# Four in-place buffers and a folded bias in the first convolution of a graph network kernel

**Trace summary.** The page is one execution under the profiler, slowest core; times in us unless marked ns, Lnnn a source line. Parts: engine busy times, 40 slices in busy tenths (PEclk is TensorE's granted clock), DMA queues, the critical chain, the costliest instruction groups (busy, mean ns, idle before and its releaser), DMA issues.

```text
span 3294.6 us, 78637 instructions
## 1 busy us (share of the span) xinstructions
PE 3081.2 (94%) x23962; PEld 2977.4 (90%) x23963; DVE 2553.0 (77%) x8033; ACT 1722.4 (52%) x3532; POOL 2071.5 (63%) x2361
## 2 busy tenths in 40 slices
PE   0999999999997999999999971999999999999998
PEld 0999999999997999999999971899999899999997
DVE  5888778888874999999999986677776676766765
ACT  1888888888884666666666640232222232222222
POOL 3555566555554565555666521788887787777774
PEclk9999999999998999999999985999999999999999
DMA  3666666666665888888888860212222222222110
GB/s 104 166 181 184 184 183 185 185 185 185 184 171 157 238 238 235 236 234 238 236 238 239 238 162 12 42 41 43 45 42 43 43 51 50 45 47 48 42 39 15
DMA packets 471219, 447.55 MB, mean 136 GB/s; under 512 B 171791, under 2 KB 426262, under 8 KB 471169
## 3 DMA queue, kind: packets, MB, share of 16 engines
q1 hardware_dynamic: 342721, 259.26, 28.0%
q0 software_dynamic: 126048, 184.62, 22.9%
q10 hardware_dynamic: 2400, 3.15, 0.3%
HBM read 317.89 MB, written 130.78 MB: 136 GB/s over the span
## 4 chain that ended last, share of the span: by engine, by line
PE 77%; POOL 9%; issue 7%; DVE 4%; DMA 2%; ACT 0%; SPq 0%; POOLq 0%; DVEq 0%; ACTq 0%
PE ps L1279 15%; PE ps L1277 15%; PE ps L1278 15%; PE ps L1291 14%; PE ps L1284 6%; PE ps L1430 3%; PE ps L1429 3%; PE ps L1431 3%; POOL sb_X L385 3%; PE ps L1298 3%; POOL sb_SG L385 2%; POOL result L464 2%; POOL rest_rows L471 1%; DVE sb_G L934 1%; DVE sb_U L1027 1%
## 5 line engine op out<-in xcount | busy, mean ns | idle before, releaser
L661 DVE TENSOR_TENSOR sb_U<-ps,sb_U 128x500 fp32r<-128x500 f32 x800 | 502.7, 670 | 170.0 <-ACT sb_U L1100 168.4
L385 POOL DMA_INDIRECT sb_GB<-hidden,sb_idx x500 | 517.9, 1036 | 176.2 <-issue 176.2
L385 POOL DMA_INDIRECT sb_G<-in_x,sb_idx x500 | 513.5, 1027 | 176.1 <-issue 175.5
L1100 ACT ACTIVATE sb_U<-ps 128x500 fp32r<-128x500 f32 x800 | 437.3, 587 | 283.2 <-PE ps L1291 210.2
L1250 ACT ACTIVATE sb_GL<-ps,sb_fb_col 128x500 f32<-128x500 f32 x416 | 282.0, 678 | 431.6 <-PE ps L1431 398.5
L1291 PE MATMUL ps<-sb_S,sb_GB 128*128 128x100 f32 x4000 | 481.2, 276 | 27.5 <-ACT sb_GB L1119 19.5
L1291 PEld LDWEIGHTS ps<-sb_S,sb_GB 128*128 128x128 f32 x4000 | 468.7, 194 | 28.7 <-issue 17.4
L1277 PE MATMUL ps<-sb_f_hi,sb_U 128*125 128x256 f32 x1664 | 473.3, 284 | 1.8 <-DVE sb_U L1029 1.7
L1278 PE MATMUL ps<-sb_f_lo,sb_U 128*125 128x256 f32 x1664 | 468.2, 281 | 0.0
L1279 PE MATMUL ps<-sb_f_hi,sb_U 128*125 128x256 f32 x1664 | 468.2, 281 | 0.0
L1243 ACT ACTIVATE sb_CTH<-ps 128x500 fp32r<-128x500 f32 x106 | 56.7, 586 | 546.9 <-PE ps L1284 546.9
(11 more groups left out here) (272 smaller groups left out, 8993.0 us busy)
## 6 DMA issues: line engine op xcount, KB each, us to landing
sb_X<-in_x SPq DMA_DIRECT2D x200, 448.0 KB
hidden<-sb_O SPq DMA_DIRECT2D x100, 448.0 KB
sb_XN<-hidden SPq DMA_DIRECT2D x100, 448.0 KB
result<-sb_O SPq DMA_DIRECT2D x100, 448.0 KB
sb_X<-in_x SPq DMA_DIRECT2D x200, 52.0 KB
sb_edge_tab<-edge_records SPq DMA_DIRECT2D x500, 2.0 KB
sb_G<-in_x,sb_idx POOLq DMA_INDIRECT x500
sb_GB<-hidden,sb_idx POOLq DMA_INDIRECT x500
```

Of the source, the lines that this page charges most:

```text
L385: gp.indirect_dma_start(out=out_t[:, j], out_offset=None, in_=table, in_offset=bass.IndirectOffsetOnAxis(ap=offsets[:, j:j + 1], axis=0), ...
L661: v.tensor_tensor(lo[:, s, d, :], banks[bank][:, 0:GN], hi[:, s, d, :].bitcast(fp32), ALU.subtract).then_inc(e["lo"], 1)
L1100: s_.activation((XTH if own else ATH)[:, s, d, :], banks[bank][:, 0:GN], ACT.Copy).then_inc(e["hi"], 1)
```

**Starting point.**

| | before |
|---|---|
| median of 3 runs | 3294.0 us (3292.71 to 3297.71) |
| profiled execution, its own time | 3296.34 us |
| profiled execution, span in the trace | 3294.6 us |
| mean granted TensorE clock | 0.976 of full speed |
| busy share over the span | TensorE 94%, VectorE 77%, ScalarE 52%, GpSimd 63% |
| busy from 400 to 900 us (first convolution) | TensorE 500.0, VectorE 403.5, ScalarE 421.6, GpSimd 298.6 us |
| DMA engines' busy share from 400 to 900 us | 0.65 |

**Computes.**

```python
def _layernorm(x, axis=-1, eps=1e-05):
    m = jnp.mean(x, axis=axis, keepdims=True)
    v = jnp.var(x, axis=axis, keepdims=True)
    return (x - m) / jnp.sqrt(v + eps)

def _mean_aggregate(x, src, tgt, num_nodes):
    summed = jax.ops.segment_sum(x[src], tgt, num_segments=num_nodes)
    count = jax.ops.segment_sum(jnp.ones((src.shape[0],), x.dtype), tgt, num_segments=num_nodes)
    return summed / jnp.maximum(count, 1.0)[:, None]

def _sage_conv(x, src, tgt, W_l, b, W_r):
    agg = _mean_aggregate(x, src, tgt, x.shape[0])
    return agg @ W_l + b + x @ W_r
...
h = jax.nn.relu(_sage_conv(x, src, tgt, W1_l, b1, W1_r))   # x is the layer norm of the input here
return _sage_conv(h, src, tgt, W2_l, b2, W2_r)
```

**Modification.** The own rows and the gathered rows get four buffers each, and are normalised in place. The bias leaves the products: 1 is added to every normalised own row, and the weights for own rows get, in the set-up, the same row added to each of their 256 rows, (b1 - column sums) / 256. Since a normalised row sums to zero, the product then holds the bias. In a turn the own rows come first (normalised, transposed, split), the edges second. The statistics are taken three groups ahead, not two; the loads of own rows wait for the transposes four groups back, and SyncE issues the store of the hidden rows ahead of them. The gathers wait for the neighbour sums four groups back. The diff is cut to the first convolution; semaphores that set-up steps share, the tail of the loops and the repair path are left out.

```diff
@@ -89,14 +90,15 @@
         lo_row = sb("lo_row", [1, NT], i32)
         stat = sb("stat", [R, NC, 4])
 
-        X, XN = sb("X", [P, 2, TN, D]), sb("XN", [P, 2, TN, D])
-        G, GB = sb("G", [P, 2, TE, D]), sb("GB", [P, 2, TE, D])
+        X4, G4 = sb("X", [P, 4, TN, D]), sb("G", [P, 4, TE, D])
+        X, XN, G, GB = X4[:, 0:2], X4[:, 2:4], G4[:, 0:2], G4[:, 2:4]
         O = sb("O", [R, 2, TN, D])
         S = sb("S", [P, 2, TE, NE])
-        idx = sb("idx", [P, 2, TE], u32)
+        idx = sb("idx", [P, 4, TE], u32)
...
 
-            own = (n < KD) == (e is b)
+            own = n < KD
             return own, n % KD, n % KD + (0 if own else KD)
 
         dst_blk, src_blk = (t.rearrange("(p j) -> p j", p=R) for t in (dst, src))
...
 
-            def load_x(g, s, first):
-                if not first:
-                    sp.wait_ge(a["xn"], g - 1)
-                load_rows(sp, X[0:R, s], rows_of(x, g), a[f"x{s}"])
+            def load_x(g, s4, first):
+                if not first:
+                    sp.wait_ge(a["T"], KD * (g - 3))
+                load_rows(sp, X4[0:R, s4], rows_of(x, g), a[f"x{s4}"])
 
             def load_records(g, s4):
                 _, starts = nc.values_load_multi_w_load_instructions(lo_row[0:1, ds(TE * g, TE)], engines=[mybir.EngineType.SP],
@@ -244,21 +246,18 @@
 
             for g in range(4):
                 load_records(g, g)
-                if g < 2:
-                    load_x(g, g, True)
+                load_x(g, g, True)
             for g in range(4):
-                load_x(g + 2, g % 2, False)
                 if g >= 3:
                     store_h(g - 3, (g - 3) % 2)
+                load_x(g + 4, g, False)
                 load_records(g + 4, g)
             with sp.Fori(1, NG // 4 - 1) as i:
                 for n in range(4):
-                    load_x(4 * i + n + 2, n % 2, False)
-                    store_h(4 * i + n - 3, (n + 1) % 2)
-                    load_records(4 * i + n + 4, n)
+                    store_h(4 * i + (n - 3), (n + 1) % 2)
+                    load_x(4 * i + (n + 4), n, False)
+                    load_records(4 * i + (n + 4), n)
             for g in range(NG - 4, NG + 3):
-                if g + 2 < NG:
-                    load_x(g + 2, g % 2, False)
...
                 if not first:
-                    pool.wait_ge(a["gn"], g - 1)
-                edge_sources(g, s4 % 2, a["idx"])
-                fetch(G[:, s4 % 2], x, idx[:, s4 % 2], a[f"ga{s4 % 2}"])
-
-            gather_x(0, 0, 0, True)
-            for g in range(1, 4):
-                gather_x(g, g, 0, g < 2)
+                    pool.wait_ge(a["A"], KD * (g - 3))
+                edge_sources(g, s4, a["idx"])
+                fetch(G4[:, s4], x, idx[:, s4], a[f"ga{s4}"])
+
+            for g in range(4):
+                if g == 2:
+                    pool.wait_ge(q["fix_ok"], 1)
+                gather_x(g, g, 0, True)
             with pool.Fori(1, NG // 4) as i:
                 for s4 in range(4):
                     gather_x(4 * i + s4, s4, i, False)
...
             after(v.tensor_scalar(bias_h[:, :, :], bias_h[:, :, :], ident[0:2, 1:2], None, ALU.mult), st)
             after(v.scalar_tensor_tensor(bias_r[0:2, :, :], bias_hi[:, :, :].bitcast(fp32), ident[0:2, 0:1], bias_h[:, :, :],
                                          ALU.mult, ALU.add), st)
+            dve.wait_ge(q["w1r"], 1)
+            after(v.tensor_tensor(fold[:, :], b1_row[:, :], banks[3][:, 0:D], ALU.subtract), st)
+            w1r_stage = weights[convs.index("w1r")][2]
+            for k in range(KD):
+                part_k = w1r_stage[:, k * D:(k + 1) * D]
+                last = v.scalar_tensor_tensor(part_k, fold[:, :], 1.0 / D, part_k, ALU.mult, ALU.add)
+            last.then_inc(q["w1r"], 1)
             for n in range(1, len(convs)):
                 weight_low(n)
             dve.wait_ge(q["carry_ld"], 16)
...
 
-            def stats_a(g, s, turn):
-                dve.wait_ge(a[f"x{s}"], 32 * (turn + 1))
+            def stats_a(g, s4, turn):
+                s = s4 % 2
+                dve.wait_ge(a[f"x{s4}"], 32 * (turn + 1))
                 for k in range(TN):
-                    v.bn_stats(ST[0:R, s, k, :], X[0:R, s, k, :])
-                dve.wait_ge(a[f"ga{s}"], 16 * TE * (turn + 1))
+                    v.bn_stats(ST[0:R, s, k, :], X4[0:R, s4, k, :])
+                dve.wait_ge(a[f"ga{s4}"], 16 * TE * (turn + 1))
                 for j in range(TE):
-                    last = v.bn_stats(ST[:, s, TN + j, :], G[:, s, j, :])
+                    last = v.bn_stats(ST[:, s, TN + j, :], G4[:, s4, j, :])
...
@@ -695,29 +704,31 @@
                 number = edge_tab[:, ds(TE * g, TE), 2]
                 v.tensor_tensor(RP[:, s, TN:], RR[:, s, TN:], number, ALU.mult)
                 dve.wait_ge(a["nmr"], g + 1)
+                v.tensor_scalar(own_shift[:, s, :], NMR[0:R, s, 0:TN], 1.0, None, ALU.add)
                 v.tensor_tensor(NMR[:, s, TN:], NMR[:, s, TN:], number, ALU.mult).then_inc(a["nme"], 1)
 
-            def turn_a(g, s, turn, first=False):
-
-                edge_ends(g + 1, 1 - s, a, first)
-                rstd_a(g + 1, 1 - s)
+            def turn_a(g, s, next_s4=None, next_turn=None, first=False, last=False):
+
+                if not last:
+                    edge_ends(g + 1, 1 - s, a, first)
+                    rstd_a(g + 1, 1 - s)
                 low_parts(g, s, a, range(2 * KD))
-                stats_a(g + 2, s, turn + 1)
+                if next_s4 is not None:
+                    stats_a(g + 3, next_s4, next_turn)
 
             stats_a(0, 0, 0)
             rstd_a(0, 0)
             edge_ends(0, 0, a, True)
             stats_a(1, 1, 0)
-            turn_a(0, 0, 0, True)
-            turn_a(1, 1, 0)
-            with dve.Fori(1, NG // 2 - 1) as i:
-                turn_a(2 * i, 0, i)
-                turn_a(2 * i + 1, 1, i)
-            low_parts(NG - 2, 0, a, range(KD))
-            rstd_a(NG - 1, 1)
-            edge_ends(NG - 1, 1, a, False)
-            low_parts(NG - 2, 0, a, range(KD, 2 * KD))
-            low_parts(NG - 1, 1, a, range(2 * KD))
+            stats_a(2, 2, 0)
+            for g in range(4):
+                turn_a(g, g % 2, (g + 3) % 4, (g + 3) // 4, g < 1)
+            with dve.Fori(1, NG // 4 - 1) as i:
+                for n in range(4):
+                    turn_a(4 * i + n, n % 2, (n + 3) % 4, i + (n + 3) // 4)
...
 
-            def norm_rows(g, s, first):
-                if not first:
-                    act.wait_ge(a["T"], KD * (g - 1))
+            def norm_rows(g, s4):
+                s = s4 % 2
+                act.wait_ge(a["nme"], g + 1)
                 for k in range(TN):
-                    last = s_.activation(XN[0:R, s, k, :], X[0:R, s, k, :], ACT.Identity, bias=NMR[0:R, s, k:k + 1],
-                                         scale=RR[0:R, s, k:k + 1])
+                    rows = X4[0:R, s4, k, :]
+                    last = s_.activation(rows, rows, ACT.Identity, bias=own_shift[:, s, k:k + 1], scale=RR[0:R, s, k:k + 1])
                 last.then_inc(a["xn"], 1)
 
-            def norm_edges(g, s, first):
+            def norm_edges(g, s4):
+                s = s4 % 2
                 act.wait_ge(a["nme"], g + 1)
-                if not first:
-                    act.wait_ge(a["A"], KD * (g - 1))
                 for j in range(TE):
-                    last = s_.activation(GB[:, s, j, :], G[:, s, j, :], ACT.Identity, bias=NMR[:, s, TN + j:TN + j + 1],
+                    rows = G4[:, s4, j, :]
+                    last = s_.activation(rows, rows, ACT.Identity, bias=NMR[:, s, TN + j:TN + j + 1],
                                          scale=RP[:, s, TN + j:TN + j + 1])
                 last.then_inc(a["gn"], 1)
...
-            norm_edges(0, 0, True)
-            norm_rows(0, 0, True)
+            norm_rows(0, 0)
+            norm_edges(0, 0)
             sqrt_a(1, 1)
 
-            def turn_a(g, s, turn, stage):
-
+            def turn_a(g, s4, turn, stage, last=False):
+
+                s = s4 % 2
                 high_parts(g, s, a, stage < 2, range(2 * KD))
-                norm_edges(g + 1, 1 - s, stage < 1)
-                norm_rows(g + 1, 1 - s, stage < 1)
+                if not last or s4 < 2:
+                    sqrt_a(g + 2, s)
+                if not last or s4 < 3:
+                    norm_rows(g + 1, (s4 + 1) % 4)
+                    norm_edges(g + 1, (s4 + 1) % 4)
                 if stage > 1:
                     relu_a(g - 2, s, turn - 1, stage < 4)
-                sqrt_a(g + 2, s)
 
             for g in range(4):
-                turn_a(g, g % 2, g // 2, g)
-            with act.Fori(2, NG // 2 - 1) as i:
-                turn_a(2 * i, 0, i, 4)
-                turn_a(2 * i + 1, 1, i, 4)
-            high_parts(NG - 2, 0, a, False, range(2 * KD))
-            norm_edges(NG - 1, 1, False)
-            norm_rows(NG - 1, 1, False)
-            relu_a(NG - 4, 0, NG // 2 - 2, False)
```

(155 more changed lines are left out.)

**Effect.** The edit cost 1.2% of the run time.

The changed kernel takes 3335.8 us (median of 4 runs, 3332.86 to 3340.47) beside 3295.4 us (4 runs) for the kernel before on the same chip. The ratio is 1.0124, with a 95% interval from 1.0107 to 1.0142: slower by about 40 us, and not faster.

A forecast was written before the change was run, and what follows sets the result against it. TensorE was taken as the bound before, a three-group loop of waits after: its terms gave 29.2 us, 9.7 a group, taken as 9.55. About 30 us more, some 5 at the start and 1 for folding gave 3328 us, range 3262 to 3354.

The forecast's parts named there:

- the ring: First convolution: waits from hidden rows' ReLU through records, gather and statistics back, over three groups; 29.2 us, 9.7 a group.
- a deduction for overlap and for address arithmetic that goes: On the loop's 9.7 us a group: parts may overlap and some address arithmetic goes, so 9.55 was taken.
- ReLU: Loop term on ScalarE: the hidden rows' ReLU, after the normalised edges, about 1.0 us.
- store and load: Loop term on SyncE: a store and a load issued, about 2.1 us.
- from there to the last record issued: Loop term on SyncE: from the store and load to the last edge record issued, table read included, 6.86 us.
- landing and indices: Loop term: the edge records land and the indices are made, about 2.6 us.
- gather: Loop term: the gather of rows from issue to use, 8.2 us.
- statistics to shifts: Loop term on VectorE: from the statistics to the scaled shifts, 3.7 us.
- normalising: Loop term: nine normalisations of the edges at 0.51 us, 4.6 us.
- the 5 us of the start: Start of the kernel: some 5 us more, since the first turn now waits for the third gather.
- 47 us on the folded bias: First convolution: four 0.12 us bias matmuls fewer a group, 9.24 to about 8.76 us if TensorE stays full; 47 us back.
- The strongest way to the other side: Shorter table read, loop fits three groups of 8.76 us, TensorE full, about 3252 us; faster in all was given 0.28.

**Why the prediction was right.**

- **The outcome.** The forecast was slower, at 3328 us with a range to 3354; the kernel took 3335.8 us. The main cause is the one forecast: the change closes a ring of waits that is longer than three groups of matmuls. SyncE, which issues the loads and stores of rows in one queue, asks for a group's edge records behind the store of hidden rows and the load of own rows, the store waits for a ReLU that comes after normalised edges, the gather needs the records, and VectorE takes the statistics of that gather ahead of the shifts that the normalised edges of the group before it need. One lap in the trace after took 28.64 us for three groups. In the traces a group takes 9.60 us, where TensorE alone needs 8.77.
- **That it is this ring.** Cut at one place, with the records asked for ahead of store and load, the kernel took 3265.2 us. Cut at another, with the statistics two groups ahead and not three, it took 3250.3 us, though the records came as late as before that cut. Both times TensorE was busy for all of 500 us in the middle of the convolution. Slowing one step of the ring by 0.75 us, with fills on GpSimd, made a group 0.19 us longer and the kernel 17 us; as the gather became some 0.2 us shorter in that run, this is about a third of what came into the lap.
- **The sum.** The terms of the ring were forecast at 29.2 us from the rows of before (added up, they make 29.1), and at 9.55 us a group after a deduction for overlap and for address arithmetic that goes. In the lap after they are: ReLU 1.0 us as forecast; store and load, with SyncE's wake-up and its address arithmetic, 2.8 and not 2.1; from there to the last record issued 5.5 and not 6.9; landing and indices 2.7 against 2.6; gather 8.2 as forecast; statistics to shifts 3.9 against 3.7; normalising 4.5 against 4.6. The largest error is the stretch from there to the last record, because SyncE's read of its table in it took 1.23 us in the median after the change and not 2.58. The sum of the terms is 28.6 us, and 9.55 us a group is what was forecast, but in part by luck: neither of the reasons for the deduction shows in the lap. Its terms follow one another without overlap, and the address arithmetic beside the table read took 4.3 us as before (6.9 - 2.6, and 5.5 - 1.2). What came off is 1.4 us of that stretch, and 0.9 us came on in store, load and small terms. Over 92 groups the trace grew by 34.5 us, where about 30 us had been forecast for 97. With the 5 us of the start and 1 us of the folding that makes 36 us; the 3328 us of the forecast stand 34 us above the 3294.0 us of the kernel before.
- **The start.** About 5 us were forecast for the first turn, which now waits for the third gather. By the neighbour sums of group 7 the kernel is 7.5 us behind. The first turn, from the neighbour sums of group 0 to those of group 1, took 16.2 us where it had taken 8.6. With the statistics two groups ahead, which takes those of the third group out of the start, it took 9.7 us: most of the delay lies there.
- **What was mis-sized in it.** The forecast put 47 us on the folded bias as if TensorE alone bounded the kernel before. Its chain of waits and its 500 us of 500 us busy said so, but they do not show how near the next limit is. With the folded bias alone the kernel took 3285.3 us, 12 us less than before, because SyncE became the bound: it had waited for 3.2 us in 500 before, waited for nothing any more, and needed 9.13 us a group. With the store moved behind the records on SyncE as well, which made the table read 1.3 us shorter, 3246.2 us came out, 48 us less than before. The 47 us are right as the worth of the matmuls on a path that is otherwise free.
- **The balance.** Over 92 groups, 9.22 - 8.77 = 0.45 us a group, 41 us, could be had from the matmuls; the ring costs 9.60 - 8.77 = 0.83 us a group, 76 us. The difference is the 34.5 us of the trace. The strongest way to the other side had been put at 3252 us: the table read gets shorter, and the ring then fits into three groups of 8.76 us. Half of that came true. The read did get shorter, but the ring was 28.6 us long, 2.4 us more than three such groups. The 3252 us is where the changed kernel ends when the statistics go back (3250.3 us).
- **Not the buffers.** The Trainium skill, Perfetto Trace Analysis, section Optimization Strategy, says that consistent bubbles on the engine that should be saturated can mean too few buffers. Here the measurements point elsewhere: the bubbles came with four buffers (30 us idle in 500) and there were none with two of them and the store behind the records, nor with four after either cut. Depth does matter together with the order: with the store ahead of the load and the statistics two groups ahead, TensorE was idle for 43 us in 500 with two buffers, and not at all with four and the other parts of the change.

**What to carry to other kernels.**

Deeper buffers do not let a kernel work ahead by themselves. Count the groups that a ring of waits spans: from the last use that releases a step, through the queues that issue in order, to the next such use. It bounds the time of a group at its length divided by that count, whatever the engines' busy shares are. A request that needs no buffer to come free (here the edge records, which have their own place in a table) should not stand in a queue behind one that does. And an engine that works further ahead must not do the far group's work in front of what the near group still needs.

Before a matmul is taken out of a full TensorE, look at the queue that only issues: busy shares do not count it, and its list of waits shows how much room it has. When that list is nearly empty, as it was before the change (3.2 us in 500), the queue may bound next. Here it did: the bias folded alone gained 12 us of 47.

**What the runs showed of the hardware that had not been expected.**

SyncE's read of five values of a table from SBUF into registers took a different time by what stood in front of it in the queue. The first line is of the kernel before, where the store of the hidden rows stands in front; the second of the kernel after, where the load of own rows does (number, then shortest/median/longest in ns from 400 to 900 us).

```profile
L235 SPq TENSOR_LOAD <-sb_lo_row x54: 1376/2576/3203, 403.8 to 893.9; - x54
```

```profile
L237 SPq TENSOR_LOAD <-sb_lo_row x52: 681/1230/1247, 404.6 to 894.7; - x52
```

With the folded bias and the order of before the median was 2.57 us; with the store put behind the records, or ahead of the load, it was 1.23 us, with the same table and the same number of values. So the 1.3 us a group go with the order of the queue. Part of it can come back elsewhere: in the kernel after, the first issue of the load of own rows stands behind the store, and it took 0.83 us in the median against 0.34 before. With the store behind the records the load follows the store as well, but there SyncE waited about 1 us at the load (57.8 us for 57 groups), and the issue took 0.34 us. By what mechanism the store lengthens what comes right behind it was not tried. The Trainium skill, DMA: Bandwidth & Descriptors, section Latency and other measured facts, gives about 600 ns as the floor of a `tensor_load`, the name that this read has in the trace. The shortest ones here, 0.68 us, agree; the section says nothing of the other 0.6 to 2 us.
